# Reordering the start and the end of each sequence in a fused attention, state-space and FFN kernel

## What was changed

- TensorE's seam: FFN blocks 0 and 1 now stand ahead of the products over `da`, block 2 ahead of B's transposes, block 3 ahead of the first x projection. The transposes wait for B alone, the B by C products for C. The next sequence's norm is turned into banks 6 and 0. The down products go to banks 6 and 7, and wait for the last FFN block only where they read it.
- VectorE and ScalarE get orders to match: the taps of B's convolution ahead of dt's logarithm, `neg_cum` ahead of C's end, the next sequence's statistics and norm earlier, the first pair's convolution later.
- GpSimd makes the first `x_w` ahead of the first `c_grow` product; its first addition of the bias waits for the first head's normalised probabilities.
- The wait for the residual stands ahead of the first output projection, not of the first in-block products.
- At the end of a sequence VectorE finishes the last pair (`tail`) ahead of the next head's `v_low`.
- The loop over the middle sequences is a Python loop: the instructions stand there twice.

```diff
@@ -543,7 +543,7 @@
             for dst, src in late:
                 sp.dma_start(dst, src).then_inc(s_late, 16)
             first_sequence()
-            with sp.Fori(1, NB - 1) as b:
+            for b in range(1, NB - 1):
                 sequence(b, False)
             sequence(NB - 1, True)
             sp.wait_ge(s_stored, 32 * NB + 32)
@@ -626,6 +626,8 @@
                     x_bias(b)
 
             def x_bias(b):
+                if first(b):
+                    pool.wait_ge(s_norm_done, 1)
                 pool.wait_ge(s_late, 16 * N_LATE)
                 pool.wait_ge(s_ln_xn, b * 3 + 1)
                 pool.tensor_tensor(x_sb[:], x_sb[:], b0_bc[:].unsqueeze(1).to_broadcast([P, NT, D]), ALU.add).then_inc(s_x_bias, 1)
@@ -671,7 +673,8 @@
                 pool.wait_ge(s_dec_ready, b + 1)
                 if first(b):
                     split_low(NH + 2, 0, 2 * D)
-                prepare(0, 0)
+                weigh_x(b, 0, 0)
+                weigh_c(b, 0, 0)
                 pair(0, 0, True, before=0)
                 pair(1, 1, True)
                 with pool.Fori(1, NPAIR // 2 - 2) as i:
@@ -693,7 +696,7 @@
                 split_low(h, h, 3 * D)
             x_bias(0)
             sequence(0, False)
-            with pool.Fori(1, NB - 1) as b:
+            for b in range(1, NB - 1):
                 sequence(b, False)
             sequence(NB - 1, True)
 
@@ -851,13 +854,15 @@
                     ins.then_inc(done, 1)
 
             def ffn_down(b):
-                pe.wait_ge(s_ffn_hid, (b + 1) * FT + 2)
+                pe.wait_ge(s_ffn_hid, (b + 1) * FT + 1)
                 for t in range(NT):
                     if t == NT - 1:
                         turn_x(b, 0, 0)
                     for f in range(FT):
                         m = P if f < FT - 1 else FR
-                        ins = mm(out_tile(FFN_BANKS[1], t), lhsT=f_hid[0:m, f, t * P:(t + 1) * P], rhs=dw_sb[0:m, f, :],
+                        if t == 0 and f == FT - 1:
+                            pe.wait_ge(s_ffn_hid, (b + 1) * FT + 2)
+                        ins = mm(out_tile((6, 7), t), lhsT=f_hid[0:m, f, t * P:(t + 1) * P], rhs=dw_sb[0:m, f, :],
                                  start=(f == 0), stop=(f == FT - 1))
                 ins.then_inc(s_ffn_out, 1)
 
@@ -879,6 +884,7 @@
                 else:
                     pe.wait_ge(s_gu_fetched, b * 32)
                 ffn_hidden(b, 0)
+                ffn_hidden(b, 1)
                 pe.wait_ge(s_da_ready, b + 1)
                 for i, (part, c) in enumerate([(after, c) for c in range(NT - 1)] + [(ones, c) for c in range(1, NT - 1)]):
                     ins = mm(bank[2][:, i * MH:(i + 1) * MH], lhsT=part[:], rhs=da[:, c, 0, :], start=True, stop=True)
@@ -888,11 +894,12 @@
                     ins = mm(bank[6][:, t * P:(t + 1) * P], lhsT=da[:, t, :, :].rearrange("p a h -> p (a h)"), rhs=upto[:],
                              start=True, stop=True)
                 ins.then_inc(s_cum_done, 1)
-                ffn_hidden(b, 1)
-                pe.wait_ge(s_conv_silu, b * (NPAIR + 2) + 3)
+                ffn_hidden(b, 2)
+                pe.wait_ge(s_conv_silu, b * (NPAIR + 2) + 2)
                 for t in range(NT):
                     ins = pe.transpose(bank[0][:, t * P:(t + 1) * P], b_t[:, t * P:(t + 1) * P], ident[:])
                 ins.then_inc(s_b_turned, 1)
+                pe.wait_ge(s_conv_silu, b * (NPAIR + 2) + 3)
                 for t in range(NT):
                     ins = mm(bank[1][:, t * P:(t + 1) * P], lhsT=b_t[:, t * P:(t + 1) * P], rhs=c_t[:, t * P:(t + 1) * P],
                              start=True, stop=True)
@@ -901,21 +908,21 @@
                 for t in range(NT):
                     ins = pe.transpose(bank[6][:, t * P:(t + 1) * P], neg_cum[:, t * P:(t + 1) * P], ident[:])
                 ins.then_inc(s_cum_turned, 1)
-                ffn_hidden(b, 2)
+                ffn_hidden(b, 3)
                 pe.wait_ge(s_cb_ev, b + 1)
                 project_x(b, 0, 0)
-                ffn_hidden(b, 3)
                 ffn_hidden(b, 4)
                 pe.wait_ge(s_cum_t_ready, b + 1)
-                pe.wait_ge(s_taps_done, b * (NPAIR + 2) + 3)
+                pe.wait_ge(s_b_ev, b + 1)
                 if not last:
-                    turn_norm(b * 3 + 3, range(NT), (6, 1)).then_inc(s_ln_turned, 1)
+                    turn_norm(b * 3 + 3, range(NT), (6, 0)).then_inc(s_ln_turned, 1)
                 ffn_hidden(b, 5)
-                pe.wait_ge(s_b_ev, b + 1)
-                project_gate(b, 0, 0)
                 if not last:
                     pe.wait_ge(s_ln_xnt, b * 2 + 3)
+                project_gate(b, 0, 0)
                 project_x(b, 1, 1)
+                if not last:
+                    pe.wait_ge(s_xnt_half, b * 2 + 3)
                 pe.wait_ge(s_dec_ready, b + 1)
                 ffn_down(b)
 
@@ -1032,10 +1039,10 @@
                         project_x(b, n + 2, par)
                     if more:
                         turn_x(b, n + 1, 1 - par)
+                    if before == 1:
+                        pe.wait_ge(s_res_ready, b + 1)
                     if before > 0:
                         project_out(b, n - 1, 1 - par, isinstance(n, int) and n == 1, False)
-                    else:
-                        pe.wait_ge(s_res_ready, b + 1)
                     in_block(b, n, par)
                     off_block(b, n, par)
                     if more:
@@ -1043,8 +1050,6 @@
 
                 make_states(b, 0, 0)
                 pair(0, 0, True, True, before=0)
-                if not last:
-                    pe.wait_ge(s_xnt_half, b * 2 + 3)
                 pair(1, 1, True, True, before=1)
                 with pe.Fori(1, NPAIR // 2 - 1) as i:
                     for par in range(2):
@@ -1078,7 +1083,7 @@
             pe.wait_ge(s_v_ev, 2)
 
             sequence(0, False)
-            with pe.Fori(1, NB - 1) as b:
+            for b in range(1, NB - 1):
                 sequence(b, False)
             sequence(NB - 1, True)
 
@@ -1228,31 +1233,31 @@
 
                 act.wait_ge(s_dt_absed, b + 1)
                 A(dt_sb[:], dt_tmp[:], ACT.Exp, scale=-1.0).then_inc(s_dt_exp, 1)
+                act.wait_ge(s_bc_done, b * 2 + 1)
+                tap_now(K, NPAIR, bank[0][:])
                 act.wait_ge(s_dt_exp, b + 1)
                 A(dt_tmp[:], dt_sb[:], ACT.Ln, bias=1.0).then_inc(s_dt_ln, 1)
-                act.wait_ge(s_bc_done, b * 2 + 1)
-                tap_now(K, NPAIR, bank[0][:])
+                ffn_tanh(b, 0)
                 conv_tanh(K, bank[0])
-                ffn_tanh(b, 0)
+                ffn_tanh(b, 1)
                 act.wait_ge(s_bc_done, b * 2 + 2)
                 tap_now(K + 1, NPAIR + 1, bank[1][:])
-                conv_tanh(K + 1, bank[1])
                 act.wait_ge(s_dec_done, b + 1)
                 A(dec[:].rearrange("p c h -> p (c h)"), bank[2][:, 0:(2 * NT - 3) * MH], ACT.Exp).then_inc(s_dec_ready, 1)
-                ffn_tanh(b, 1)
+                conv_tanh(K + 1, bank[1])
+                ffn_tanh(b, 2)
                 if first(b):
                     act.wait_ge(s_v_done, NH)
                     w_high(NH, 0, 2 * D)
                     w_high(NH + 1, 1, 2 * D)
                 act.wait_ge(s_b_turned, b + 1)
                 copy_out(b_sb[:].rearrange("p t n -> p (t n)"), bank[0][:], s_b_ev)
-                ffn_tanh(b, 2)
+                ffn_tanh(b, 3)
                 pair_conv_start(b, 0)
-                conv_tanh(K + 2, bank[2])
-                ffn_tanh(b, 3)
                 ffn_tanh(b, 4)
                 if not last:
                     xn_half(b * 2 + 2, 6)
+                conv_tanh(K + 2, bank[2])
                 ffn_tanh(b, 5)
                 gate_tanh(b, 0, 0)
                 if not last:
@@ -1342,7 +1347,7 @@
             v_high(0, 0, 0, 0)
             exps(0, 0, 0)
             sequence(0, False)
-            with act.Fori(1, NB - 1) as b:
+            for b in range(1, NB - 1):
                 sequence(b, False)
             sequence(NB - 1, True)
 
@@ -1560,6 +1565,7 @@
                    dtb_bc[:].unsqueeze(1).to_broadcast([P, NT, MH]), ALU.add).then_inc(s_dt_biased, 1)
                 dve.wait_ge(s_dt_biased, b + 1)
                 stt(out=wide(dt_tmp), in0=wide(dt_raw), scalar=-1.0, in1=wide(dt_raw), op0=ALU.mult, op1=ALU.max).then_inc(s_dt_absed, 1)
+                conv_taps(K, NPAIR, bank[0])
                 dve.wait_ge(s_dt_ln, b + 1)
                 stt(out=wide(dt_sb), in0=wide(dt_raw), scalar=0.0, in1=wide(dt_tmp), op0=ALU.max, op1=ALU.add).then_inc(s_dt_ready, 1)
                 dve.wait_ge(s_dt_ready, b + 1)
@@ -1567,30 +1573,29 @@
                     ins = stt(out=da[:, :, i, :], in0=dt_sb[:], scalar=-1.0, in1=exp_a[:].unsqueeze(1).to_broadcast([P, NT, MH]),
                               op0=ALU.mult, op1=ALU.mult)
                 ins.then_inc(s_da_ready, 1)
-                conv_taps(K, NPAIR, bank[0])
```

(21 more changed lines are left out.)

## The program it belongs to

```python
x = x + _L0_attn_ref(layernorm(x)) + _L0_ffn_ref(layernorm(x))      # 16 causal heads; dense 256x256
xn = layernorm(x)
# Mamba-2
gate, hbc, dt = split(xn @ in_proj_w)
hbc = silu(conv1d(hbc, conv_w) + conv_b)                             # x, B and C
dt = softplus(dt + dt_bias)
cum = cumsum(dt * A, axis=chunk)
scores = einsum('bcihn,bcjhn->bcijh', C_c, B_c) * exp(masked diff of cum) * dt_c
Y = scores . x_c + C_c . prev_states * exp(cum) + D * x
out = rmsnorm(Y * silu(gate)) @ out_proj_w
# FFN on the same xn
hdn = silu((xn @ gate_w.T) * gate_s) * ((xn @ up_w.T) * up_s)
x = x + out + (hdn @ down_w.T) * down_s
```

## The kernel as it stood

| what | value |
|---|---|
| time, median of 3 runs | 1950.06 us (1949.08 to 1952.24) |
| the profiled execution: its own time, its span | 1958.19 us, 1956.3 us |
| mean granted TensorE clock | 0.989 |
| PE busy | 1880.3 us (96%) |
| DVE busy | 1510.6 us (77%) |
| ACT busy | 1327.8 us (68%) |
| POOL busy | 826.7 us (42%) |
| chain that ended last | PE 59%, issue 25%, ACT 6%, DVE 6%, POOL 3% |

### One profiled run, no edit

One profiled execution on the slowest core, in us unless ns is written; L12 is line 12 of the kernel. 1 busy time (PEld: TensorE's weight loads), 2 busy tenths in 40 slices (PEclk: granted clock), 3 DMA queues, 4 the chain that ended last, 5 costly groups with the idle time before them and its releaser, 6 DMA issues.

```text
span 1956.3 us, 42682 instructions
## 1 busy us (share of the span) xinstructions
PE 1880.3 (96%) x12642; PEld 1595.0 (82%) x12642; DVE 1510.6 (77%) x2732; ACT 1327.8 (68%) x2983; POOL 826.7 (42%) x997
## 2 busy tenths in 40 slices
PE   8999989999999999999999999999999999899998
PEld 7888778888888877888878886788888888688886
DVE  6886668888788566888878846788888883588886
ACT  4663379999555247999845514799985551399996
POOL 2110268888200025777710001677770000077776
PEclk9999999999999999999999999999999999899999
DMA  6330446665332114454522211454542221154542
GB/s 232 121 121 1 140 150 200 198 210 198 119 96 79 59 47 126 153 164 150 169 88 75 86 52 46 137 165 152 163 156 86 86 64 52 49 164 151 164 150 88
DMA packets 122058, 239.92 MB, mean 123 GB/s; under 512 B 10832, under 2 KB 48912, under 8 KB 121872
## 3 DMA queue, kind: packets, MB, share of 16 engines
q1 hardware_dynamic: 122000, 239.18, 37.8%
HBM read 198.37 MB, written 37.62 MB: 121 GB/s over the span
## 4 chain that ended last, share of the span: by engine, by line
PE 59%; issue 25%; ACT 6%; DVE 6%; POOL 3%; ACTq 0%; POOLq 0%; DVEq 0%
PE bank L710 26%; PE bank L977 9%; PE bank L964 5%; PE bank L944 5%; PE bank L953 3%; PE both L710 2%; PE bank L936 2%; PE bank L817 2%; ACT span_b L1269 2%; DVE conv_acc L1444 1%; ACT place L1269 1%; ACT bank L1179 1%; DVE shared L1470 1%; PE both L817 1%; ACT state L1092 1%
## 5 line engine op out<-in xcount | busy, mean ns | idle before, releaser
L710 PE MATMUL bank<-xn_r,w_r 128*128 128x512 f32 x2268 | 573.4, 402 | 4.0 <-issue 3.1
L710 PEld LDWEIGHTS bank<-xn_r,w_r 128*128 128x128 f32 x2268 | 418.2, 191 | 88.2 <-issue 4.3
L1444 DVE SCALAR_TENSOR_TENSOR conv_acc<-bank,conv_sb,conv_acc 128x511 f32<-128x511 f32 (+2 forms) x408 | 304.6, 747 | 42.0 <-DVE conv_acc L1444 17.1
L598 POOL TENSOR_TENSOR shared<-shared,c_t 128x768 f32<-128x768 f32 x128 | 233.1, 1821 | 110.3 <-ACT shared L1275 110.3
L577 POOL TENSOR_TENSOR rstd<-var_eps,minus_half 128x4 f32<-128x4 f32 (+2 forms) x12 | 9.7, 808 | 626.6 <-DVE var_eps L1373 626.6
L1097 ACT ACTIVATE place_r<-bank 128x512 fp32r<-128x512 f32 (+1 forms) x320 | 159.7, 557 | 130.0 <-PE bank L710 102.2
L977 PE MATMUL bank<-wo_n,place 128*128 128x256 f32 x1024 | 242.6, 380 | 5.1 <-issue 2.8
L1360 DVE TENSOR_TENSOR place_r<-bank,place_r 128x512 fp32r<-128x512 f32 (+1 forms) x320 | 186.7, 632 | 77.0 <-ACT place_r L1097 76.9
L977 PEld LDWEIGHTS bank<-wo_n,place 128*128 128x128 f32 x1024 | 184.8, 190 | 26.1 <-issue 3.3
L710 PE MATMUL bank<-place_r 128*128 128x512 f32 (+3 forms) x960 | 189.4, 338 | 8.2 <-DVE place_r L1360 5.8
L710 PEld LDWEIGHTS bank<-place_r 128*128 128x128 f32 x960 | 152.2, 189 | 26.2 <-DVE place_r L1360 10.8
(11 more groups left out here) (163 smaller groups left out, 3565.4 us busy)
## 6 DMA issues: line engine op xcount, KB each, us to landing
place_r<-cum_rows SPq DMA_DIRECT2D x128, 512.0 KB, 4.7
w_r<-pair_split SPq DMA_DIRECT2D x96, 512.0 KB, 3.7
w_r<-qkv_split SPq DMA_DIRECT2D x48, 512.0 KB, 4.0
pair_split<-w_r SPq DMA_DIRECT2D x32, 512.0 KB, 4.1
qkv_split<-w_r SPq DMA_DIRECT2D x16, 768.0 KB, 3.9
w_r<-qkv_split SPq DMA_DIRECT2D x48, 256.0 KB, 3.2
wo_n<-out_split SPq DMA_DIRECT2D x96, 128.0 KB, 3.4
raw<-in_w_pair SPq DMA_DIRECT2D x32, 256.0 KB, 4.0
```

Of the source, the lines that this page charges most:

```text
L598: pool.tensor_tensor(c_grow[:, par, :, :], c_grow[:, par, :, :], c_t[:, P:W].unsqueeze(1).to_broadcast([P, 2, W - P]), ALU.mult).then_inc( ...
L710: ins = mm(out, lhsT=w(a), rhs=m(b), start=(start and i == 0), stop=(stop and i == 2), **kw)
L1444: stt(out=conv_acc[:, back:W], in0=src[:, 0:W - back], scalar=conv_sb[:, ch, TAPS - 1 - back:TAPS - back], in1=conv_acc[:, back:W], op0=AL ...
```

## Expected

The prediction took TensorE, busy for 96% of the span, to bound the kernel. Savings of 11 + 14 + 2.4 + 2 us, less 2 us for new or later waits, gave about 27 us: 1923 us, range 1912 to 1938 us.

## Measured

Change in run time: -2.4%.

The changed kernel takes 1904.76 us (median; 1903.72 to 1905.98) against 1951.15 us for the kernel before beside it (1949.08 to 1954.63): ratio 0.9755, 95% interval 0.9741 to 0.9768. The profiled executions, which the rows come from, lie further apart: spans of 1902.3 us and 1956.3 us.

What follows compares the result with a forecast made beforehand.

Steps and rivals of the forecast that it cites:

- The wait for C goes: In the seams, B's taps in VectorE's gap and a third FFN block make C ready before TensorE wants it: 11 us.
- The norm's 2.4 us: TensorE's waits for the normalised input xn: of the 5.2 us listed, about 2.4 us go.
- The wait for the first x_w goes: In each seam, GpSimd making x_w first finishes it under the down products, so TensorE's wait goes: 14 us.
- The later pairs keep their pace: In the later pairs, the shifted c_grow product delays nothing, being wanted only after the projections.
- The written-out loop at nothing: Writing out the loop over the middle sequences was put at no gain.
- The last y at 2 us: Before the last output projections, about 2 us of the 2.3 us wait go.
- The other side: TensorE waits for VectorE in each seam and doubled code costs instruction fetches: 8 us more per seam, about 1956 us; slower 0.04.

## Afterwards

### Why the prediction was right in direction and too small in size

**The main cause.** TensorE bounds this kernel, and the change took away its two long waits in every seam: about 2.9 us for C's convolution and 3.6 us for the first `x_w` (the weighted x that GpSimd makes for the first states). In the four seams TensorE stood still for 29.7 us before and does not after, and they became 38.1 us shorter, of 54.0 us between the profiled executions. Each of these waits cost more than its length, because the clock granted to TensorE fell to half behind seven of these eight waits and the next matmuls ran slower. In the profiled executions 31.3 us of the difference are time without a matmul, and 22.7 us are the same 12642 matmuls being busy for less time. They lie further apart than the medians (46.4 us), and the one before had a low mean clock, 0.989. With throw-away products put into the two waits of the kernel before, and nothing released earlier, the kernel became 10.7 us faster. The Trainium skill, "TensorE: Matmul & The Clock Gate", "Part 1: The HAM clock gate", has the array throttled by default and released by activity, between 1.2 and 2.4 GHz; this trace agrees, with 0.50 in the 4.5 us behind a 3.6 us wait and 1.00 where the wait was filled.

**The step that failed: a wait was priced at its idle time.** The prediction summed idle times of the list of waits, 11 + 14 + 2.4 + 2 - 2 = 27 us, and had no term for the clock, though the mean granted clock of 0.989 stood in the table of the kernel before. In the profiled pair the busy time fell by 22.7 us; at the medians, 46.4 us less the 31.3 us of standing still leave about 15 us, an estimate. Its size could have been estimated from the kernel before alone: a mean clock of 0.989 over 1956.3 us is 21.5 us lost, and its executions in one round of timing ran from 1950.4 us at 0.993 to 1958.4 us at 0.988. The range from 1912 us up left no room for this term on the lower side.

**The waiting summed up nearly right, in part by luck.** 31.3 us less were stood still, against the 27 us. But about 3 us of it were the loop's turn and 2.0 us the first normalisations, neither of which was in the sum; 2.8 us came from another row than the one that had been named for the last y; and later waits for `x_w` took back 4.6 us, where 2 us had been allowed for all of them.

**The wait for C goes: right, and under-sized.** The forecast was that filling VectorE's gap with B's taps and putting a third FFN block ahead of the transposes makes C ready in time. With the seam's new order, in which the transposes also wait for B alone, the whole 11.5 us went; which of the three did how much was not measured. The seam's new order alone is worth 22.7 us, not the 13.4 us that its two terms had (11 us and 2.4 us for the norm). The seams stand still for 15.2 us less, of which the norm and a hidden block gave 3.6 us, and 6.9 us are the clock behind the stall. The norm's 2.4 us came as forecast: its three waits of 0.8 us in the seams are gone.

**The wait for the first x_w goes: right, and 14 us is the wrong split of it.** The order of two products on GpSimd made that stall: the changed kernel has none there, and with the `c_grow` product put back ahead of the first `x_w` all four stalls came back, 3.60 to 3.67 us each. That cost 17.2 us by the medians and 15.2 us by the ratios to the kernel before. 6.8 us of it are the clock, since filling the stall with throw-away products gave that much back; the rest, 10.3 us by the medians, is waiting. The forecast had the down products end near 741.6 us from rows that do not show it; the trace has their last row at 738.65 us, 2.95 us long, which agrees.

**"The later pairs keep their pace" was wrong.** It held that the moved `c_grow` product (GpSimd's product with C, which the later output of the pair needs) would disturb nothing, as it is wanted late. But GpSimd now has the first `c_grow` product, two carries of the states, the second `c_grow` product and the second `x_w` in one unbroken row of 6.3 us (721.73 to 728.07 us), and TensorE's wait for the second `x_w` is 1.6 us, against 0.65 us in the kernel that has the old order on GpSimd and the stall filled with throw-away products, at full clock. So 1 us per sequence was given back. What had to be added up was the helper engine's own list: what it has to do from there to its next deadline, not only when this one product is wanted.

**The written-out loop at nothing: wrong by about 3 us.** With the loop put back on all engines the kernel took 1907.93 us in place of 1904.76 us; the ratios to the kernel before (0.9757 and 0.9755) do not tell the two apart, the traces do. TensorE stood still for 2.86 us where the loop went round, with "issue" as the releaser, and the products behind it took 4.49 us in place of 3.01 us; the stage around it became 3.6 us longer. The list of waits before had it: 5.5 us ahead of the projections with "issue" as the releaser, the longest 3.1 us. What the engine does in that gap (the jump itself, or the code behind it) was not tried and stays open.

**The last y at 2 us, the first bias left out: wrong term and a missing one.** The 2 us were taken from a wait of the projections for `hid`, which stands unchanged at 2.3 us. The move of the last y removed another wait, 0.92 us in three sequences, listed as "issue". GpSimd's bias addition, which the prediction never mentions, no longer runs beside VectorE's first normalisations: 1.27 us in place of 3.35 us, and TensorE waits 2.0 us less. Both put back together cost 8.5 us by the medians and 3.7 us by the ratios. In the trace 3.6 us are standing still and 5.8 us busy time of TensorE, with one drop of the clock behind the start's wait and one behind a wait of 2.85 us that the changed kernel has too; the latter's 1.6 us are not the edits' own. The size of this part stays open between these figures.

**The other side** (VectorE becoming the new wait in each seam, 1956 us) did not come: TensorE does not stand still in a seam of the changed kernel, and the seams became 9.5 us shorter each. The doubled code, which was to cost fetches of instructions, shows no net cost: with the loop put back the kernel became slower.

**The parts** (the seam's new order, `x_w`'s place, the last y with the first bias, the loop) are 22.7, 17.2, 8.5 and 3.2 us by the medians, 51.6 us in sum, and 22.7, 15.2, 3.7 and 0.4 us, 42.0 us, with the last three by the ratios. The whole is 46.4 us, between the two. The kernel before had medians 6.6 us apart in these comparisons (1951.15 and 1957.72 us), so the parts can't be added up more closely than that.

### What to carry to other kernels

Where the bounding engine is TensorE, price a wait at its idle time plus what the granted clock takes behind it, and look at the clock row and at the duration of the first matmuls behind each wait before summing; here the clock added two thirds to the waiting that `x_w`'s place cost (6.8 us on 10.3 us). Size such a term with a margin, as the clock does not fall behind every wait of the same length. When no real work can be moved into a wait, throw-away products into a free bank win back the clock part alone. When an operation is moved forward on a helper engine, add up that engine's list up to its next deadline, and read "issue" gaps at a loop's turn as time that writing the loop out can return.

### What the runs showed of the hardware

- Stalls of 2.7 to 3.8 us on TensorE were followed by a stretch at 0.50 of the full clock in most cases, not in all. In the profiled kernel before, the second sequence's 2.85 us wait for C had none, and the first, third and fourth (2.86 to 2.92 us) had one. The wait of 2.84 to 2.85 us for the second `x_w` of the first sequence had one with the loop put back and with the last y and the first bias put back, and none in the changed kernel. Behind the stalls of 3.60 to 3.67 us ahead of the first states, left unfilled, the clock fell all twelve times in three kernels.
- Throw-away 128x128 float32 products count as activity: 26 matmul instructions in 3.17 us of a 3.6 us stall kept the clock at 1.00.
- Four VectorE operations of one tensor and a scalar, all operands in SBUF, took 3.35 us beside a 2.48 us GpSimd addition and 1.27 us without it, 2.6 times as long. With the seam's new order alone the addition began 1.2 us ahead of them, beside only a part of them, and they took 2.23 us. The Trainium skill, "GPSIMD Engine Reference", "Specifications", has GpSimd's SBUF interfaces shared with VectorE, with contention for some forms of VectorE instructions; these rows show it for this one.
- A dynamic loop around the whole sequence cost TensorE 2.86 us of standing still at its one turn in the changed kernel, 3.13 us in the kernel before and 3.43 us with the seam's new order alone; the clock fell behind it each time.
